# A six-layer decoder in one kernel: cross attention weights loaded during the scan, a new order for its first batch, and the two heads of a pair placed on halves of the TensorE array

## The chip, the cores and the metric

The kernel runs on one core of a Trainium2 chip. The metric is the device time of one execution in microseconds (us), lower is better. A profiled execution gives the span from its first to its last instruction and every engine's instructions: TensorE (PE, with its weight loads as PEld), VectorE (DVE), ScalarE (ACT), GpSimd (POOL) and the DMA queue of SyncE (SP).

## The reference, cut to what matters

Six sublayers work on x (8 sequences of 256 tokens, width 128, float32), each as `x = x + f(layernorm(x))`: a Mamba block, a cross attention, a mixture of experts, a channel attention, a correlation attention and a quantized feed-forward. The change touches the first three.

```
# Mamba, 256 channels, 64 states: one recurrence for each channel and state
h = h * exp(delta * A) + (delta * u) * B_t ;  y_t = sum over states of h * C_t
# cross attention, 16 heads of width 64; the context has 77 text, 16 image, 163 audio rows
sim = (q k_text^T + q rel_k[dist]) / 8 ;  out = softmax(sim) (v_text + rel_v[dist])
out += softmax(q k_image^T / 8) v_image * (tanh(alpha) + 1)
out += softmax(q k_audio^T / 8) v_audio * (tanh(beta) + 1) ;  out = out Wo + bo
# experts: one shared, 7 routed, the two best of each token, weighed by their shares
```

## The kernel before

The stages run one after another (the list STAGES in decoder), each with its own buffers, and each ends with a barrier. Inside a stage every engine has its own program, and semaphores order them; an engine runs its instructions in program order.

**mamba_stage.** The tokens are cut into four quarters of 512. For each quarter and each of the 64 states, POOL multiplies by a row of B that SP has fetched to all partitions (`fetch`, four buffers), ACT makes the decays, DVE runs the scan (L516), PE turns the state (`turn_state`, L620), ACT weighs it, and PE adds it up (`add_up`, L629 and L631). At the start of every quarter the PE program holds a written-out order in which the first `add_up` calls come late, because in quarters 1 to 3 the output of the quarter before still passes through the same banks; then a loop of `turn_state(n)`, `add_up(n - 1)` follows.

**cross_attention_stage.** It has a setup, then eight batches, then a closing part. In the setup SP loads all weights; the image and audio rows of the context ("far") are projected for all batches at once (`project_far`, five steps); q for the first 92 positions of all batches ("near") is computed pair of heads by pair (L1159) and turned into the relative scores `rel` (L1213); and batch 0 is projected in seven steps (`project`: 0 turns the context, 1 and 2 are q, 3 and 4 are k, 5 and 6 are v). Setup products pass through the two banks `pj`, of which ACT copies one and DVE the other.

In a batch, PE's step n computes the scores of head n (L1239, and the relative part at L1242), projects one step of the next batch at some n (AT_HEAD), turns the attention of head n - 3 (L1254) and multiplies head n - 4 by v (L1269). DVE takes maxima (L1074), reciprocals (L1081, L1083) and copies the turned attention (L1095, L1097); ACT does the exponentials (L971) and copies outputs (L984); POOL normalizes (L883).

Heads come in pairs of 64 + 64 partitions of q and k. For one head, the scores use the whole array: POOL writes a copy of the pair's q in which the other head's half is zero (`stage_q`, L867), and PE multiplies 128 rows by it. In the product with v all 128 columns of the pair are computed, and ACT copies half of them for each head (L984, twice a pair).

**experts_stage.** After routing, POOL scatters all token rows to DRAM in order of expert (L1426), SP reads them back in groups of 256 (`rows`, L1397), and POOL fetches the weights of each group (`fetch_weights`, L1420, 768 KB each): the first during the scatter, the next three right after it.

Of the kernel before, what the change touches and what calls it, by code (L numbers as in the profile page):

```python
# [17 lines left out]
P = 128  # L18
# [108 lines left out]
def mamba_stage(nc, io, x_res):  # L127
# [18 lines left out]
    with ExitStack() as ctx:  # L146
# [25 lines left out]
        work = [sb(f"work{i}", [P, B * PADDED]) for i in range(4)]  # L172
# [45 lines left out]
        b_stored = [sem("b_stored0"), sem("b_stored1")]  # L218
        b_loaded = [sem(f"b_loaded{i}") for i in range(B_DEEP)]
# [29 lines left out]
        def _(sp):  # L249
# [304 lines left out]
        def _(pe):  # L554
# [112 lines left out]
            for quarter in range(QUARTERS):  # L667
                n0 = quarter * NS
                turn_state(n0, 0)
# [28 lines left out]
def cross_attention_stage(nc, io, x_res):  # L698
# [21 lines left out]
    Q_DEEP = 8  # L720

    with ExitStack() as ctx:
# [6 lines left out]
        weights = sb("weights", [P, 7, INNER])  # L729
# [21 lines left out]
        q_z = sb("q_z", [P, Q_DEEP, L])  # L751
        one_half = sb("one_half", [P, 2])
# [22 lines left out]
        y_bank = banks[:, 6, 0:L]  # L775

        loaded, kv_loaded = sem("loaded"), sem("kv_loaded")
# [16 lines left out]
        half_marked, q_staged = sem("half_marked"), sem("q_staged")  # L794
# [9 lines left out]
        LOADS = [(ident, "ident"), (w_o, "c_wo"), (bias_o, "c_bo"), (rel_k, "c_rel_k"),  # L804
# [7 lines left out]
        FAR_AT = {0: 0, 2: 1, 4: 2, 6: 3}  # L812
# [13 lines left out]
        def _(sp):  # L826
            sp.dma_start(w_q, io["c_weights"][:, 0, :]).then_inc(loaded, 16)
            for dst, src in LOADS:
                sp.dma_start(dst[:], io[src]).then_inc(loaded, 16)
            sp.dma_start(far_in, io["c_ctx"][:, 0::2, :]).then_inc(far_loaded, 16)  # L830
            sp.dma_start(weights[:, 1:7, :], io["c_weights"][:, 1:7, :]).then_inc(kv_loaded, 16)

            def load(b, slot, last=False):
                for c in range(2):
                    after(sp, pj_done[c], (b - 1) * UNITS + 1)
                sp.dma_start(ctx_in[:], io["c_ctx"][:, bass.ds(2 * b, 2), :]).then_inc(ctx_loaded, 16)
# [17 lines left out]
        def _(pool):  # L854
            norm_rsqrt(nc, pool, norm)
            pool.wait_ge(norm.xn_ready, 4)
            pool.wait_ge(loaded, 16 * (len(LOADS) + 1))
# [7 lines left out]
            def stage_q(slot, n):  # L865

# [4 lines left out]
            for c in range(2):  # L871
                pool.wait_ge(pj_copied[c], 3)
            for n in range(Q_DEEP):
                stage_q(0, n)
# [1632 lines left out]
```

## Time and profile before

| | |
|---|---|
| median of 3 runs | 1857.43 us (1853.43 to 1858.12) |
| the profiled execution | 1854.45 us, span 1852.7 us |
| Mamba before the scan | to 84 us |
| the scan and its end | 84 to 771.4 us |
| cross attention, setup | 771.4 to 841.9 us |
| cross attention, eight batches | 841.9 to 1271.6 us |
| cross attention, closing part | 1271.6 to 1312 us |
| experts | 1312 to 1530 us |
| the other three layers | 1530 to 1852.7 us |

In timeline rows the numbers are start, duration, engine, line, operation, output<-input, stationary rows*columns and moving partitions x elements; in brackets stands the idle time before and what ended it. A float32 matmul appears as two passes, each with a weight load. Recorded ends of matmuls overlap the next matmul's start, so spacing is read from starts.

### The profile page before, as it was taken

What the parts mean: (1) busy time and instruction counts of PE and PEld (TensorE: products, weight loads), DVE (VectorE), ACT (ScalarE), POOL (GpSimd) and SP (SyncE); (2) the same over time, 40 slices, a digit from 0 to 9 for tenths busy, and PEclk for the clock granted to TensorE, in tenths of its full rate; (3) what the DMA queues carried; (4) which work ended last, traced back from release to release, by engine and by line L of the source; (5) the groups of instructions that cost most, each with busy time, mean ns of one, the idle gap of its engine ahead of it and who ended that gap; (6) DMA issues with size and microseconds to landing.
All of it is one profiled execution on the core that took longest, in us unless ns stands there. A gap on an engine that the chain in (4) does not pass through costs nothing. (4 is left out here: it accounts for less than half of the span.)

```text
span 1852.7 us, 33870 instructions
## 1 busy us (share of the span) xinstructions
PE 1640.7 (89%) x9006; PEld 1200.1 (65%) x9008; DVE 1322.5 (71%) x2249; ACT 1298.0 (70%) x4096; POOL 1086.2 (59%) x1226
## 2 busy tenths in 40 slices
PE   5599999999999999789999999999689966999724
PEld 2456566666655666458888888878458964788613
DVE  6889989998998999636666666674423334676677
ACT  4699989998999899537777777773312225998323
POOL 1189988997999799406555565573173533332124
PEclk9599999999999999899999999999799987999855
DMA  1133323332333233310000000010224544232000
GB/s 43 40 95 104 106 92 100 104 107 86 103 107 102 85 104 106 122 55 4 9 9 9 6 4 8 6 40 2 88 94 158 201 139 106 66 86 57 22 19 23
DMA packets 75773, 130.47 MB, mean 70 GB/s; under 512 B 11027, under 2 KB 33691, under 8 KB 75275
## 3 DMA queue, kind: packets, MB, share of 16 engines
q1 hardware_dynamic: 70056, 106.81, 19.2%
q0 software_dynamic: 5600, 22.30, 3.5%
q8 instruction: 48, 0.79, 0.2%
q14 instruction: 69, 0.57, 0.1%
HBM read 117.69 MB, written 14.29 MB: 71 GB/s over the span
## 5 line engine op out<-in xcount | busy, mean ns | idle before, releaser
L292 POOL TENSOR_TENSOR m_work<-m_du,m_b_rows 128x1024 f32<-128x1024 f32 x256 | 600.4, 2366 | 135.6 <-DVE m_work L516 70.9
L516 DVE TENSOR_TENSOR_SCAN m_work<-m_banks,m_work 128x1024 f32<-128x1024 f32 x256 | 578.6, 2284 | 19.8 <-ACT m_banks L378 8.3
L378 ACT ACTIVATE m_banks<-m_delta,m_a_neg 128x510 f32<-128x510 f32 x512 | 363.0, 806 | 1.2 <-DVE m_work L516 1.2
L620 PEld LDWEIGHTS m_banks<-m_ident,m_work 128*128 128x128 f32 x2048 | 224.9, 142 | 145.2 <-DVE m_work L516 98.9
L620 PE MATMUL m_banks<-m_ident,m_work 128*128 128x128 f32 x2048 | 278.6, 279 | 22.2 <-DVE m_work L516 18.4
L971 ACT ACTIVATE c_e_b<-c_banks,c_nmax 128x77 f32<-128x77 f32 (+2 forms) x768 | 243.4, 342 | 72.8 <-DVE c_nmax L1074 71.9
L883 POOL TENSOR_TENSOR c_e_b<-c_e_b,c_z_inv 128x154 f32<-128x154 f32 (+2 forms) x384 | 170.2, 474 | 160.4 <-DVE c_z_inv L1083 158.4
L629 PE MATMUL m_banks<-m_hc,m_ident 128*128 128x512 f32 x512 | 263.3, 596 | 0.4
L394 ACT ACTIVATE m_hc<-m_banks,m_c_cols 128x256 f32<-128x256 f32 x512 | 244.2, 592 | 0.0
L389 ACT ACTIVATE m_hc<-m_banks,m_c_cols 128x256 f32<-128x256 f32 x388 | 196.1, 580 | 24.1 <-PE m_banks L620 24.1
L631 PE MATMUL m_banks<-m_hc,m_ident 128*128 128x512 f32 (+1 forms) x512 | 209.1, 490 | 0.0
L631 PEld LDWEIGHTS m_banks<-m_hc,m_ident 128*128 128x128 f32 x512 | 97.6, 191 | 122.9 <-issue 122.9
L971 ACT ACTIVATION_READ_ACCUMULATOR c_e_b<-c_banks,c_nmax 128x1 f32 x768 | 164.7, 215 | 0.0
L1074 DVE TENSOR_REDUCE c_nmax<-c_banks 128x2 f32<-128x154 f32 (+2 forms) x384 | 104.7, 329 | 71.2 <-PE c_banks L1242 70.4
L1956 PE MATMUL h_banks<-h_e_b,h_q_heads 128*128 128x256 f32 x512 | 133.6, 385 | 1.9 <-POOL h_q_heads L1825 1.9
L1269 PE MATMUL c_banks<-c_at_b,c_v_b 128*128 128x256 f32 x512 | 133.1, 382 | 1.4 <-DVE c_at_b L1097 0.8
L1895 DVE TENSOR_REDUCE h_nmax<-h_banks 128x2 f32<-128x512 f32 x128 | 88.2, 691 | 55.1 <-PE h_banks L1966 55.1
L1859 ACT ACTIVATE h_e_b<-h_banks,h_nmax 128x256 f32<-128x256 f32 x256 | 119.1, 472 | 9.8 <-DVE h_nmax L1895 2.0
L1956 PEld LDWEIGHTS h_banks<-h_e_b,h_q_heads 128*128 128x128 f32 x512 | 88.7, 193 | 11.5 <-POOL h_q_heads L1825 2.2
L1269 PEld LDWEIGHTS c_banks<-c_at_b,c_v_b 128*128 128x128 f32 x512 | 87.2, 190 | 11.9 <-DVE c_at_b L1097 5.1
L1825 POOL TENSOR_TENSOR h_q_heads<-h_q_t,h_z_inv 128x16 f32<-128x16 f32 x128 | 28.1, 220 | 105.9 <-PE h_banks L1956 76.6
L1097 DVE COPY c_at_b<-c_banks 128x512 f32<-128x512 f32 x128 | 86.6, 676 | 0.0
(399 smaller groups left out, 2788.2 us busy)
## 6 DMA issues: line engine op xcount, KB each, us to landing
m_b_rows<-m_b_scratch SPq DMA_DIRECT2D x256, 256.0 KB, 3.1
h_v_stack<-h_piece_scratch SPq DMA_DIRECT2D x48, 96.0 KB
h_k_stack<-h_piece_scratch SPq DMA_DIRECT2D x144, 32.0 KB
c_weights<-in_c_weights SPq DMA_DIRECT2D x1, 3072.0 KB, 12.2
h_piece_scratch<-h_pieces SPq DMA_DIRECT2D x8, 384.0 KB, 2.8
e_x_sorted<-in_e_fill SPq DMA_DIRECT2D x1, 2838.0 KB
e_rows<-e_x_sorted SPq DMA_DIRECT2D x22, 129.0 KB, 3.0
e_y_back<-e_y_pairs SPq DMA_DIRECT2D x8, 256.0 KB, 4.8
```

Of the source, the lines that this page charges most:

```text
L292: nc.gpsimd.tensor_tensor(bx[slot % 2].rearrange("p (k n) -> p k n", k=CT), du[:, :, cols], over_k(b_rows[:, slot, :]), ALU.mult).then_inc ...
L378: ins = nc.scalar.activation(time(decay[slot % 2])[:, 2 * k:2 * k + 2, 1:], time(delta[:, k, cols])[:, :, 1:], ACT.Exp, scale=a_neg[:, k, ...
L389: ins = nc.scalar.activation(hc[:, slot, i * DI:(i + 1) * DI], turned_block(i), ACT.Identity, scale=c_col(quarter, i, j))
L394: ins = nc.scalar.activation(hc[:, slot, i * DI:(i + 1) * DI], turned_block(i), ACT.Identity, scale=c_col(quarter, i, j))
L516: nc.vector.tensor_tensor_scan(state[slot], decay[slot], bx[slot], 0.0, ALU.mult, ALU.add)\
L620: ins = nc.tensor.transpose(turned_block(i)[:, k * P:(k + 1) * P], state[slot % 2][:, k * QUARTER + i * P:k * QUARTER + (i + 1) * P], iden ...
L629: nc.tensor.matmul(banks[:, y_bank, :], ident[:], hc[:, slot, 0:2 * DI], start=start, stop=stop)
L631: nc.tensor.matmul(banks[:, y_bank + 1, 0:width], ident[:], hc[:, slot, 2 * DI:2 * DI + width], start=start, stop=stop).then_inc(summed, 1)
L883: ins = nc.gpsimd.tensor_tensor(e_b[:, n % DEEP, :, k0:k1], e_b[:, n % DEEP, :, k0:k1], bcast(z_inv[:, n % DEEP, :, seg], k1 - k0), ALU.mult)
L971: ins = nc.scalar.activation(e_b[:, n % DEEP, a, k0:k1], s_bank[n % 2][:, a, k0:k1], ACT.Exp, bias=nmax[:, n % DEEP, a, seg:seg + 1], accu ...
L1269: ins = nc.tensor.matmul(o_bank[pair % 2][:, m % 2, :], v[:, kt, pair * P:(pair + 1) * P], at_b[:, m % 2, kt, :], start=(kt == 0), stop=(k ...
L1956: ins = nc.tensor.matmul(y_bank[b % 2], q_heads[:, a, m, :], e_b[:, n % DEEP, a, :], start=(m == 0 and a == 0), stop=(m == H - 1 and a == 1))
```

## The change

1. The cross attention's weights get a buffer of their own, made before both stages (two of Mamba's work buffers lie in it until the scan begins). SP loads them in seven pieces of 512 KB during the scan's second quarter, between the rows of B.
2. In the scan's first quarter PE goes straight into the regular order.
3. The cross attention's setup is reordered: the context is loaded first; batch 0's context, k and v are projected together with the far steps (FIRST_STEPS), then near q on four banks, then batch 0's q. The bias addition on POOL and two small DVE operations come later.
4. `stage_q` goes. Scores are computed for two heads at a time, each with 64 rows of the array and a bank of its own (three score banks in the order BANK_OF). The product with v is computed for two heads at a time, each with 64 columns, into one bank, which ACT copies with one instruction a pair.
5. In the experts, the second to fourth weight fetch wait until the second group of rows has landed.

```diff
 # mamba_stage, SP, each quarter
-                steps(nc.sync, fetch, quarter, B_DEEP, B_DEEP)
+                for j in range(NS):
+                    fetch(quarter, j, quarter * NS + j, j % B_DEEP)
+                    if quarter == 1 and j % 8 == 4 and j // 8 < 7:
+                        i = j // 8
+                        if i == 0:
+                            sp.wait_ge(scan_setup, 1)
+                        sp.dma_start(c_weights[:, i, :], io["c_weights"][:, i, :]).then_inc(c_loaded, 16)
 # mamba_stage, PE
+                if quarter == 0:
+                    for j in range(8):
+                        turn_state(j, j % HC_DEEP, first=(j == 1))
+                        if j > 0:
+                            add_up(j - 1, (j - 1) % HC_DEEP, start=(j == 1))
...
 # cross_attention_stage, banks
-        s_bank = [banks[:, 2 + i, :].rearrange("p (a n) -> p a n", a=2) for i in range(2)]
+        near_bank = [pj, [banks[:, 2, :], banks[:, 3, :]]]
+        s_bank = [banks[:, i, :].rearrange("p (a n) -> p a n", a=2) for i in (2, 3, 6)]
-        o_bank = [banks[:, 6 + i, :].rearrange("p (a n) -> p a n", a=2) for i in range(2)]
+        o_bank, y_bank = banks[:, 7, 0:L], banks[:, 7, L:2 * L]
+        FIRST_STEPS = (0, 3, 4, 5, 6, 1, 2)
+    BANK_OF = (0, 1, 2, 0, 1, 2, 0, 1, 2, 0, 1, 2, 0, 1, 0, 2)
 # SP
-            sp.dma_start(w_q, io["c_weights"][:, 0, :]).then_inc(loaded, 16)
+            sp.dma_start(far_in, io["c_ctx"][:, 0::2, :]).then_inc(far_loaded, 16)
+            sp.dma_start(ident[:], io["ident"]).then_inc(far_loaded, 16)
+            sp.dma_start(ctx_in[:], io["c_ctx"][:, 0:2, :]).then_inc(ctx_loaded, 16)
...
-            sp.dma_start(weights[:, 1:7, :], io["c_weights"][:, 1:7, :]).then_inc(kv_loaded, 16)
 # POOL, ahead of the bias addition L858
-            pool.wait_ge(norm.xn_ready, 4)
+            pool.wait_ge(xnt_ready, 4)
 # POOL, each head
-                    if n + Q_DEEP < H:
-                        stage_q(slot, n + Q_DEEP)
...
 # ACT, output copy of a pair
-                        for a in range(2):
-                            half = slice(a * DH, (a + 1) * DH)
-                            ins = nc.scalar.activation(o_b[half, pair, :], o_bank[pair % 2][half, a, :], ACT.Copy)
-                        ins.then_inc(o_copied, 1)
+                        nc.scalar.activation(o_b[:, pair, :], o_bank, ACT.Copy).then_inc(o_copied, 1)
 # PE, setup (after the far context is turned)
+            project(0, 0, 0)
+            for t in range(TILES):
...
+                if t == 11:
+                    project_far(0)
+            for place in range(1, 5):
+                project(0, FIRST_STEPS[place], place)
+                project_far(place)
+            pe.wait_ge(xnt_ready, 4)
...
+                    nc.tensor.matmul(near_bank[pair % 2][c][:, 0:4 * NEAR], w_q[:, pair * P:(pair + 1) * P],
...
+            for place in (5, 6):
+                project(0, FIRST_STEPS[place], place)
 # PE, scores in a batch
-                    if n < H:
-                        pe.wait_ge(q_staged, b * H + (n + 1))
+                    if n < H and n % 2 == 0:
                         after(pe, exp_done, b * H + (n - 1))
                         for a in range(2):
-                            ins = nc.tensor.matmul(s_bank[n % 2][:, a, :], q_z[:, n % Q_DEEP, a * P:(a + 1) * P],
-                                                   k[:, n // 2, :], start=(a == 0), stop=(a == 1),
+                            for par in range(2):
+                                half = slice(par * DH, (par + 1) * DH)
+                                nc.tensor.matmul(s_bank[BANK_OF[n + par]][:, a, :], q_of[slot][half, n // 2, a * P:(a + 1) * P],
+                                                 k[half, n // 2, :], start=(a == 0), stop=(a == 1), skip_group_check=True)
+                        for m in range(n, n + 2):
+                            nc.tensor.matmul(s_bank[BANK_OF[m]][0:NEAR, 0, 0:TEXT], rel_b[:, slot, m, :],
...
 # PE, product with v
-                    if n > LAG:
+                    if n > LAG and (n - LAG) % 2 == 0:
                         m = n - LAG - 1
+                        pair = m // 2
                         pe.wait_ge(t_copied, b * H + (m + 1))
+                        after(pe, o_copied, b * PAIRS + (pair - 0))
...
                         for kt in range(2):
-                            ins = nc.tensor.matmul(o_bank[pair % 2][:, m % 2, :], v[:, kt, pair * P:(pair + 1) * P],
-                                                   at_b[:, m % 2, kt, :], start=(kt == 0), stop=(kt == 1))
-                        ins.then_inc(out_done, 1)
+                            for par in range(2):
+                                half = slice(par * DH, (par + 1) * DH)
+                                ins = nc.tensor.matmul(o_bank[half, :],
+                                                       v[:, kt, pair * P + par * DH:pair * P + (par + 1) * DH],
+                                                       at_b[:, par, kt, :], start=(kt == 0), stop=(kt == 1))
+                        ins.then_inc(out_done, 2)
 # experts_stage, POOL, after the scatter
+            pool.wait_ge(row_loaded[1], 16)
             for i in range(1, W_RING):
                 fetch_weights(i)
```

## Rows read from the trace of the kernel before

**Rows 1.** Windows: length, PE, PEld, DVE, ACT, POOL busy (instructions), PE clock, DMA, GB/s
```profile
841.90:1271.60 429.70, 412.75 (x2422) 353.45 (x2422) 283.56 (x973) 320.38 (x1727) 265.13 (x637) 1.00 0.03 10
```

**Rows 2.** Timeline of DVE in the scan's start and after it.
```profile
96.70 4.50 DVE L516 TENSOR_TENSOR_SCAN m_work<-m_banks,m_work 128x1024 f32<-128x1024 f32 x2
...
116.83 4.47 DVE L516 TENSOR_TENSOR_SCAN m_work<-m_banks,m_work 128x1024 f32<-128x1024 f32 x2
...
121.81 4.56 DVE L516 TENSOR_TENSOR_SCAN m_work<-m_banks,m_work 128x1024 f32<-128x1024 f32 x2
```

**Rows 3.** DMA issues: number, KB each, median us from issue to landing.
```profile
m_b_rows<-m_b_scratch SPq DMA_DIRECT2D x256, 256.0 KB, 3.1
...
e_rows<-e_x_sorted SPq DMA_DIRECT2D x22, 129.0 KB, 3.0
...
c_weights<-in_c_weights SPq DMA_DIRECT2D x1, 512.0 KB, 3.5
...
e_w_routed<-in_e_routed,e_w_row POOLq DMA_INDIRECT x22, 5.1
```

**Rows 4.** Timeline of the cross attention's setup.
```profile
783.06 4.52 POOL L858 TENSOR_TENSOR x_res<-x_res,c_bias_o 128x2048 f32<-128x2048 f32 x1 [1.30 <-DVE c_q_b L115]
...
783.43 4.25 DVE L1009 TENSOR_SCALAR c_rel_k<-c_rel_k 128x168 f32<-128x168 f32 x1
...
790.20 3.15 PE L1143 MATMUL c_banks<-c_at_b,c_weights 128*128 128x128 f32 x16 [3.11 <-DVE c_xn_t L1014]
...
803.48 1.40 PE L1159 MATMUL c_banks<-c_xn_t,c_weights 128*128 128x368 f32 x4
...
826.92 12.94 PE L1213 MATMUL c_banks<-c_near,c_rel_k 64*77 64x64 f32 x368
...
841.99 1.91 PE L1239 MATMUL c_banks<-c_k_b,c_q_z 128*128 128x256 f32 x4 [2.13 <-POOL c_q_z L867]
```

**Rows 5.** Timeline of the fourth batch: steps with and without a projection.
```profile
1022.62 1.94 PE L1181 MATMUL c_banks<-c_xn_t,c_weights 128*128 x8
...
1025.69 1.03 PE L1239 MATMUL c_banks<-c_near,c_q_z 128*128 128x256 f32 x4
1026.56 0.31 PE L1242 MATMUL c_banks<-c_ident,c_rel_b 77*92 77x77 f32 x2
1026.71 0.60 PE L1254 MATMUL c_banks<-c_ident,c_e_b 128*128 128x128 f32 x4
1027.15 1.03 PE L1269 MATMUL c_banks<-c_at_b,c_v_b 128*128 128x256 f32 x4
```

**Rows 6.** Timeline of DVE for one head, in the same batch.
```profile
1026.91 0.82 DVE L1074 TENSOR_REDUCE c_nmax<-c_banks 128x2 f32<-128x154 f32 x3 [0.32 <-PE c_banks L1242]
1027.64 0.18 DVE L1081 RECIPROCAL c_z_inv<-c_z_sum 128x6 f32<-128x6 f32 x1
...
1028.22 0.68 DVE L1097 COPY c_at_b<-c_banks 128x512 f32<-128x512 f32 x1
```

**Rows 7.** Timeline: first score matmuls of two batches; windows: ACT, two heads' exponentials.
```profile
1004.87 1.03 PE L1239 MATMUL c_banks<-c_near,c_q_z 128*128 128x256 f32 x4
...
1059.50 1.05 PE L1239 MATMUL c_banks<-c_k_b,c_q_z 128*128 128x256 f32 x4
...
1007.10:1010.88 3.78, 3.78 (x24) 1.00 0.09 35
```

**Rows 8.** Timeline of PE where the closing part begins, by two windows.
```profile
1275.38 0.28 PE L1224 MATMUL c_banks<-c_w_o,c_o_b 128*128 128x128 f32 x1
1275.59 0.32 PE L1283 MATMUL c_banks<-c_rel,c_weights 77*64 77x64 f32 x2
...
1275.59 22.35 PE L1283 MATMUL c_banks<-c_rel,c_weights 77*64 77x64 f32 x368
```

**Rows 9.** Timelines of SP and of PE where the experts' groups begin.
```profile
1383.84 15.39 SPq L1397 DMA_DIRECT2D e_rows<-e_x_sorted  x6
...
1391.38 0.69 PE L1671 MATMUL e_banks<-e_ident,e_rows 128*128 128x128 f32 x2 [2.40 <-DMA e_rows<-e_x_sorted]
```

More of the change, by code:

```diff
@@ L668, in _ @@
                 n0 = quarter * NS
+                if quarter == 0:
[3 more added lines that the diff above has]
+                            add_up(j - 1, (j - 1) % HC_DEEP, start=(j == 1))
+                    with nc.tensor.Fori(8, NS - HC_DEEP + 1, HC_DEEP) as j:
+                        for i in range(HC_DEEP):
+                            pe_step(quarter, j + i, j + (n0 + i), i)
+                    continue
                 turn_state(n0, 0)
@@ L885, in body @@
                     ins.then_inc(normed, 1)
-                    if n + Q_DEEP < H:
-                        stage_q(slot, n + Q_DEEP)
-                    elif not last:
-                        stage_q(1 - slot, n + Q_DEEP - H)
                     if not last:
@@ L922, in keep_far, with copy_projected @@
                 ins.then_inc(far_kept, 1)
-            for pair in range(PAIRS):
-                if pair in FAR_AT:
-                    keep_far(FAR_AT[pair])
-                act.wait_ge(near_q, 2 * pair + 1)
-                nc.scalar.activation(
-                    near[:, :, :].rearrange("p i (b a) -> p b a i", a=PAIRS)[:, 0:B // 2, pair, :],
-                    pj[0][:, 0:4 * NEAR].rearrange("p (b i) -> p b i", b=4), ACT.Copy, scale=DH ** -0.5)\
-                    .then_inc(near_copied[0], 1)
-            keep_far(4)
-            def copy_projected(b, slot, step):
-                act.wait_ge(pj_done[0], b * UNITS + (step + 1))
+            def copy_projected(b, slot, step, place=None):
+                act.wait_ge(pj_done[0], b * UNITS + ((step if place is None else place) + 1))
                 i = (step - 1) % 2
@@ L950, in copy_projected @@
                 ins.then_inc(pj_copied[0], 1)
-            for step in range(UNITS):
-                copy_projected(0, 0, step)
+            for place, step in enumerate(FIRST_STEPS[0:5]):
+                copy_projected(0, 0, step, place)
+                keep_far(place)
+            act.wait_ge(loaded, 16 * len(LOADS))
+            nc.scalar.activation(factor[:], factor[:], ACT.Tanh).then_inc(act_setup, 1)
+            for pair in range(PAIRS):
+                act.wait_ge(near_q, 2 * pair + 1)
+                nc.scalar.activation(
+                    near[:, :, :].rearrange("p i (b a) -> p b a i", a=PAIRS)[:, 0:B // 2, pair, :],
+                    near_bank[pair % 2][0][:, 0:4 * NEAR].rearrange("p (b i) -> p b i", b=4), ACT.Copy, scale=DH ** -0.5)\
+                    .then_inc(near_copied[0], 1)
+            for place in (5, 6):
+                copy_projected(0, 0, FIRST_STEPS[place], place)
             for g, (i0, i1) in enumerate(NEAR_GROUPS):
@@ L1152, in project_far, with project @@
                 ins.then_inc(far_done, 1)
-            for pair in range(PAIRS):
-                if pair in FAR_AT:
-                    project_far(FAR_AT[pair])
-                for c in range(2):
-                    after(pe, near_copied[c], pair)
-                    nc.tensor.matmul(pj[c][:, 0:4 * NEAR], w_q[:, pair * P:(pair + 1) * P],
-                                     xb[:, 4 * c:4 * c + 4, 0:NEAR], start=True, stop=True).then_inc(near_q, 1)
-            project_far(4)
-            def project(b, step):
+            def project(b, step, place=None):
                 units = b * UNITS
+                place = step if place is None else place
                 i = (step - 1) % 2
@@ L1172, in project @@
                 for c in range(2):
-                    after(pe, pj_copied[c], units + step)
-                    if isinstance(b, int) and b == 0 and step == 0:
+                    after(pe, pj_copied[c], units + place)
+                    if isinstance(b, int) and b == 0 and step == 1:
                         pe.wait_ge(near_copied[c], PAIRS)
```

134 lines of the change are left out of this document (61 added, 73 removed).

## The prediction

> **What bounds the kernel now.** I read the page first: it shows PE busiest, but over six layers with different limits, so the stages of the table above were read one at a time with windows and timelines. The scan takes 687 us and its loop is not touched; what the change can win lies in five places.
>
> In the eight batches of the cross attention PE is busy for 412.75 of 429.70 us at full clock, ACT for 320.38 and DVE for 283.56 [rows 1]. The timeline of a head says the same: scores, relative part, turn and product with v follow each other without a gap, 1025.69 to 1026.56 to 1026.71 to 1027.15, and a recorded 1.03 takes 0.86 until the next start, so a head costs 0.87 + 0.15 + 0.44 + 0.86 = 2.32 us [rows 5]. A batch takes 1059.50 - 1004.87 = 54.6 us [rows 7], of which 16 x 2.32 = 37.1 are heads. Of these, scores and products with v (27.7) are the ones whose arrays are half used.
>
> **How far two heads go side by side.** Rows already there show halves of the array. Split by rows, 368 passes of 64 columns take 12.94 us at L1213, 35 ns each [rows 4]; a full pass of 256 columns takes 215 ns [rows 5], so 64 columns alone should take 54. Two run at once. Split by columns, 368 passes of 64 columns take 22.35 us at L1283, 61 ns each [rows 8]: no gain at all by the rate. But the first two of them start together, at 1275.59 [rows 8], and their moving operand `rel[:, par::2, i]` picks every 184th number, while `at_b` in the new product is contiguous. So the price of the product for a pair lies between 4 x 0.215 = 0.86 us (side by side) and 8 x 0.215 = 1.72 (one after the other, as today); at L1283's rate a column would cost even more, 8 x 256 x 0.95 ns = 1.94. I take 0.86 for the operand's sake and keep 1.94 as the other end.
>
> The Trainium skill, TensorE: Matmul & The Clock Gate (Part 3, measured speedup) gives 2.38 times for three column tiles at once; an estimate by that figure puts the product of a pair near the lower end, and the rate of L1283 here does not agree.
>
> Changing from the full array to a half costs something too. In a run of equal matmuls the next starts 0.17 us before the recorded end (1.03 against 0.86). From L1224 to L1283 the record ends at 1275.66 and the next starts at 1275.59, 0.07 before it [rows 8]: 0.10 is lost. A pair has three such changes (into the scores, out of them, into the product).
>
> **The batches.** PE's own work for a pair falls from 4.64 to 4.64 - 0.87 - 0.86 + 0.30 = 3.2 us, 11.4 a batch and 91 over eight: the most that could come. But the order of waits now closes a loop. The scores of pair n wait for the exponential of head n - 2 and stand on PE behind the product of pair n - 4, n - 3; this waits for DVE's copy of head n - 3, and DVE makes that copy only after the maximum of head n, that is, after the same scores. Without a projection: from scores to maximum 1.22 [rows 5, 6], plus 0.20 for two changes of mode; maximum 0.80; from the reciprocal's start to the copy's end 1028.90 - 1027.64 = 1.26 [rows 6]; product 0.86, with 0.10 to start it; change 0.10. Sum 4.54, against 4.64 now. PE idles for more than 1 us in it.
>
> With a projection of q (a record of 1.94 less 0.17 is 1.77 [rows 5]) between scores and turn, the copy waits for the turn: 1.4 + 0.2 to the projection's start, 1.77, turn with its tail 0.6, copy 0.85, product 0.96, change 0.10: 5.7 to 5.9, against 4.64 + 1.77 = 6.4 now. Going through a batch so:
> - n = 0: the pair's scores cost 1.45 instead of 2 x 1.02 ahead of the output projection, 0.4 won; n = 2: scores, maximum and two exponentials' half of 3.78 [rows 7], 1.42 + 0.80 + 1.9 = 4.2, 0.1 won.
> - n = 4 and 6 (q): 0.7 each. n = 8: the k projection (about 2.0) comes after the first turn, beside DVE's work; PE's own 1.45 + 0.44 + 2.0 + 0.44 + 0.96 + 0.10 = 5.4 sets it, against 6.65: 1.3 won. n = 10: DVE still holds the k copies and the maximum comes 0.45 late, 5.0 against 4.64: 0.35 lost. n = 12 (k): 6.05 against 6.65, 0.6 won.
> - n = 14 to the next batch: 4.95 to the product of heads 10 and 11; a v step 1.72 and a turn 0.44 to 7.1; then the last v step waits to 8.9 for DVE, where maximum 15, two reciprocals and the copies of 12 and 13 stand ahead of the first v copy; 0.86, turn, product to 11.2; the copy of 14 waits for that product (`at_b` holds one pair), then a v copy and the copy of 15, 2.6; product and change to 14.9. Now 54.6 less the other steps is 13.3: 1.6 lost.
>
> Won 2.0 a batch, and half a microsecond in the last one, which projects nothing: 14.5 for eight. POOL loses its copies of q and ACT half its output copies; neither stands in the loop, so they count nothing.
>
> Bounds: if the loop were looser than I read it, the floor is PE's 91; if the product gains nothing, 0.86 a pair come back 64 times (55), and at L1283's rate 1.08 (69).
>
> **Setup of the cross attention.** Before, its first weights multiply at 790.20, after all x has been turned and copied, and the first score matmul starts at 841.99 [rows 4]. After, the weights are there, and the context comes first. The norm ends at about 783.0, where POOL's L858 is released [rows 4]. PE does far step 0 (3.15) and the last four turns (0.85) by 787.0; eight steps, four of projection and four far, of about 1.85 (each some 2000 columns, as q's 1.77) end at 801.8; near q takes 8 x 1.23 (a record of 1.40 less 0.17 [rows 4]) on twice the banks, so that the copies hide: 811.6; two q steps with two waits for copies, 4.3: 815.9; L1213 12.94; then 1.6 of the 2.13 wait for POOL, since q needs no copy: 830.4. One thing is against it: POOL's L858 (783.06 + 4.52 = 787.58) and DVE's L1009, which ends at 787.68 after 4.25 us [rows 4], show a DVE operation from SBUF to SBUF held while POOL runs; L858 now runs from 787.5 beside DVE's copy of the image keys, which can be held to 792: 2.0. That gives 832.4, 9.6 us won; I take 10. Bounds: 14 without the hold and with fewer waits, 6 if each of the eight steps waits half a microsecond for its copy.
>
> **The scan's first quarter.** From 96.70 to 116.83 six scans take 20.13 us, while two take 4.98 in the regular order [rows 2], so 20.13 - 14.94 = 5.2 are lost there. The regular order should lose one at most: 4 won, 3 to 5 the bounds. The weights' pieces on SP's queue cost nothing as long as a row of B is in time: it is asked for three steps of 2.5 ahead, and 3.5 for a piece of 512 KB plus 3.1 for the row behind it [rows 3] is 6.6 of 7.5. The Fori on SP becomes plain code, off every path.
>
> **Experts.** SP asks for the first rows at 1383.84, and PE has the second group's, which it turns ahead of all else, at 1391.38 [rows 9]: both land beside three weight fetches. In the median rows take 3.0 [rows 3], with the second issue 0.5 later 1387.4: 4 won. The fetches then start at 1387.4 and the first takes 5.1 [rows 3] and some 1 to issue: 1393.5. Group 0's first part is 16 passes of 256 columns, 3.4 at 0.215 and twice that at half clock, say 5 from 1388, so group 1 asks for it at 1393. Bounds: 0, when it comes 4 late, to 4.
>
> **Sum.** 1854.45 - 14.5 - 10 - 4 - 4 = 1822. The profiled execution lies 3.0 below the median, so for a median 1823 to 1825; I say 1823.
>
> **The rivals.**
> - *Each change of mode empties the array.* Then the whole tail of 0.17 and a weight load of 0.1 are paid instead of 0.10: 0.17 more, three times a pair, 64 pairs: 33 in all if every change is on the loop, 13 if only the tail is. 1836 to 1856. For it: the order alternates modes as no part of the kernel does now. Against: the 0.10 above. The Trainium skill, TensorEngine Tiling (Array Packing), Tiling Modes, Key Properties, says that a change of the tiling mode drains the engine; at the change in rows 8 less than the tail is lost.
> - *The two products do not run side by side* (the one on the other side). The place is L1269's line, the price 55 to 69: 1878 to 1892, slower. It decides from the point where a pair's product costs (1857.4 - 1823) / 64 = 0.54 more than assumed, 1.4 us. For it: L1283's 61 ns a pass. Against: its common starts and its stride.
> - *The loop is looser:* DVE runs ahead because the maximum of head n is ready while exponentials run (ACT takes 320 of 430 us). Then half of the gap between 14.5 and 91 could come: 1785 to 1800.
> - *A weight piece delays a row of B*, or the setup gives half back: up to 2 us for each of seven pieces: 1837.
>
> **How the numbers follow.** Forecast 0.55 (1823, own range 1808 to 1838); array emptied 0.12; no products side by side 0.13; looser loop 0.14; late rows or setup 0.06. The range takes the forecast, the looser loop and the emptied array: 1790 to 1858, with 0.13 above and some 0.05 below left out. What a measurement here can tell from no change is 0.3%, 5.6 us. Faster: 0.55 + 0.14 + 0.06 + 0.09 of the emptied array = 0.84; the same 0.03, the emptied array's upper end; slower 0.13.
>
> **What would show it.** A batch of 52 to 53 us from first scores to first scores, with PE idle between turns and products; four score passes of a pair in 0.86 us, starts in twos; the same at the product (1.72 or more there is the second rival); first score matmul of batch 0 some 10 us sooner after the scan; the scans of the first quarter 5 us a pair from the start; PE at group 0 of the experts 4 us sooner. The prediction is wrong if the batches change by more than 4 us each, which only the loop or the products can do.

## The result, and the profile after

The changed kernel takes 1843.89 us (median, 1839.68 to 1845.55) against 1854.36 of the kernel before on the same chip: ratio 0.9932, 95% interval 0.9919 to 0.9944. The profiled execution took 1841.39 us, 13.1 less than that of before; its span is 1839.3, 13.4 less. The direction was as forecast, but the gain, 10.5 us, is under a third of the 34 that were forecast (1857.4 to 1823).

Taken stage by stage from the two spans:

| stage | before, us | after, us | won | forecast |
|---|---|---|---|---|
| start to the scan's last add into x_res | 772.06 | 770.77 | 1.3 | 4 |
| from there to the first score matmul | 69.9 | 58.0 | 11.9 | 10 |
| first score matmul to the last output projection (eight batches) | 429.6 | 434.8 | -5.2 | 14.5 |
| SP's first request for rows to the last group's turn (experts) | 116.8 | 112.9 | 3.9 | 4 |
| all else | | | 1.5 | 0 |

So two of the four parts came, the scan gave a third of its part, and the largest, the batches, turned into a loss. Batches are numbered 0 to 7, so the second batch is batch 1. A step goes from one pair's first score pass to the next pair's; the tail is a batch's last step, from the scores of heads 14 and 15 to the next batch's first scores. The windows of the eight batches after (from first scores to first scores; columns as in [rows 1]) show where the loss lies:

```profile
828.75:882.75 54.00, 43.83 (x283) 29.95 (x283) 34.14 (x122) 36.48 (x208) 24.49 (x64) 0.91 0.01 4
882.75:934.75 52.00, 44.05 (x316) 31.22 (x314) 34.56 (x123) 36.87 (x209) 24.48 (x64) 1.00 0.03 8
934.75:990.26 55.51, 45.72 (x316) 32.44 (x314) 35.14 (x123) 37.00 (x209) 24.48 (x64) 0.97 0.03 8
990.26:1046.19 55.93, 46.08 (x316) 32.65 (x314) 35.01 (x123) 37.10 (x209) 24.49 (x64) 0.96 0.03 7
1046.19:1102.81 56.62, 46.83 (x316) 33.10 (x314) 35.14 (x123) 37.00 (x209) 24.48 (x64) 0.95 0.03 7
1102.81:1158.33 55.52, 45.83 (x316) 32.58 (x314) 35.02 (x123) 37.09 (x209) 24.49 (x64) 0.96 0.02 7
1158.33:1214.83 56.50, 48.55 (x317) 34.73 (x315) 34.57 (x123) 36.87 (x209) 24.49 (x64) 0.91 0.07 20
1214.83:1263.54 48.71, 36.18 (x258) 24.06 (x256) 36.38 (x113) 34.34 (x201) 35.65 (x62) 0.93 0.07 21
```

The column to read is the granted clock. The second batch had 1.00 and took 52.0 us, 0.6 less than the forecast 52.6 (54.6 less 2.0). The others had 0.91 to 0.97 and took up to 56.6. Before, the eight batches together had 1.00 [rows 1]. The five runs of the changed kernel differ the same way: 1839.68 and 1841.39 us at a mean granted clock of 0.932, 1843.89 and 1845.02 at 0.929, 1845.55 at 0.927.

The side-by-side part itself works. PE's timeline for a pair in the second batch, and the page's group of the product:

```profile
920.24 1.14 PE L1239 MATMUL c_banks<-c_near 64*128 64x256 f32 x8
921.30 0.55 PE L1242 MATMUL c_banks<-c_ident,c_rel_b 77*92 77x77 f32 x4
921.69 1.31 PE L1255 MATMUL c_banks<-c_ident,c_e_b 128*128 128x128 f32 x8
923.85 1.08 PE L1271 MATMUL c_banks<-c_at_b,c_v_b 128*64 128x256 f32 x8 [0.85 <-DVE c_at_b L1092]
924.87 1.12 PE L1169 MATMUL c_banks<-c_weights,c_ctx_t 128*128 128x512 f32 x2
```
```profile
L1271 PE MATMUL c_banks<-c_at_b,c_v_b 128*64 128x256 f32 x512 | 71.0, 399 | 52.5 <-DVE c_at_b L1092 50.4
```

Eight score passes take 1.06 to the next start and the eight of the product 1.02, where 8 x 0.215 = 1.72 would be one after the other: four pass times and some 0.16 to 0.20 on top. The product reads 71.0 us busy, but it has 52.5 us of idle time ahead of it, nearly all for DVE's copy of the turned weights. That idle is the loop of waits that the forecast wrote down. What the forecast left out is what the idle does to PE. Here is PE at the seam of the third and the fourth batch, first the timeline, then windows of 2 us:

```profile
986.62 0.66 PE L1255 MATMUL c_banks<-c_ident,c_e_b 128*128 128x128 f32 x4
989.25 1.08 PE L1271 MATMUL c_banks<-c_at_b,c_v_b 128*64 128x256 f32 x8 [1.97 <-DVE c_at_b L1092]
990.26 1.83 PE L1239 MATMUL c_banks<-c_near 64*128 64x256 f32 x8
992.02 0.89 PE L1242 MATMUL c_banks<-c_ident,c_rel_b 77*92 77x77 f32 x4
992.71 4.54 PE L1223 MATMUL c_banks<-c_w_o,c_o_b 128*128 128x128 f32 x32
997.18 1.14 PE L1239 MATMUL c_banks<-c_near 64*128 64x256 f32 x8
```
```profile
987.00:989.00 2.00, 0.28 (x3) 0.04 (x1) 2.00 (x5) 0.12 (x1) 0.00 (x0) 1.00 0.00 0
989.00:991.00 2.00, 1.75 (x12) 1.14 (x14) 0.12 (x1) 0.38 (x1) 0.00 (x0) 0.89 0.00 0
991.00:993.00 2.00, 2.00 (x11) 1.32 (x8) 0.26 (x2) 0.00 (x0) 0.00 (x0) 0.50 0.30 82
993.00:995.00 2.00, 2.00 (x15) 2.00 (x15) 1.28 (x6) 1.33 (x9) 0.00 (x0) 0.76 0.06 23
```

PE waits 1.97 us for DVE ahead of the last product. Right behind it the granted clock falls from 1.00 (2.4 GHz) to 0.50 (1.2 GHz), the scores take 1.83 instead of 1.14, the output projection is stretched too, and the next scores start 6.92 us after the first, where the second batch needed 5.36. The other place is ahead of the scores of heads 4 and 5, in the third batch from 942.38 to 944.66:

```profile
944.66 1.13 PE L1239 MATMUL c_banks<-c_k_b,c_q_b 64*128 64x256 f32 x8 [2.28 <-ACT c_e_b L970]
945.72 0.55 PE L1242 MATMUL c_banks<-c_ident,c_rel_b 77*92 77x77 f32 x4
946.11 3.62 PE L1158 MATMUL c_banks<-c_xn_t,c_weights 128*128 x8
```

The projection takes 3.62 us instead of the second batch's 1.94, and the step 8.05 instead of 5.77; of that difference 0.6 remains where the clock stays at 1.00 (experiment 4), so 1.7 is the fall. Not every such stretch has one: in the second batch PE idled 2.12 us at the same place, and the clock stayed at 1.00.

Setup, scan and experts after, by timelines; they answer to [rows 4], [rows 2] and [rows 9]:

```profile
785.05 4.51 POOL L875 TENSOR_TENSOR x_res<-x_res,c_bias_o 128x2048 f32<-128x2048 f32 x1 [4.58 <-DVE c_xn_t L1027]
786.64 3.00 DVE L1015 COPY c_k_b<-c_k_ip 128x128 f32<-128x128 f32 x1
...
828.75 1.13 PE L1239 MATMUL c_banks<-c_k_b,c_q_b 64*128 64x256 f32 x8 [1.66 <-POOL c_rel_b L880]
```
```profile
98.43 4.46 DVE L526 TENSOR_TENSOR_SCAN m_work<-m_banks,m_work 128x1024 f32<-128x1024 f32 x2
...
103.77 4.46 DVE L526 TENSOR_TENSOR_SCAN m_work<-m_banks,m_work 128x1024 f32<-128x1024 f32 x2
...
108.92 4.47 DVE L526 TENSOR_TENSOR_SCAN m_work<-m_banks,m_work 128x1024 f32<-128x1024 f32 x2
```
```profile
1377.83 1.11 PE L1675 MATMUL e_banks<-e_ident,e_rows 128*128 128x128 f32 x4 [5.58 <-DMA e_rows<-e_x_sorted]
1379.08 5.69 PE L1686 MATMUL e_banks<-e_rows_t,e_w_routed 128*128 128x256 f32 x16
```

The experts' rows of both groups are now turned together, at 1377.83, 2.4 us after SP asked for the first at 1375.40; before, the second group's came 7.5 us after.

### The profile page after: what moved, and what is told of

The parts are those of the page before. It is cut to its first block and busy times, and to the rows that moved or that the text cites. A ratio compares the mean times of both kernels' runs of the same rounds, so it can differ in the third digit from the quotient of the medians.

```text
span 1839.3 us, 32736 instructions
## 1 busy us (share of the span) xinstructions
PE 1578.3 (86%) x9006; PEld 1092.5 (59%) x9008; DVE 1317.3 (72%) x2246; ACT 1269.9 (69%) x4032; POOL 1026.4 (56%) x1098
## 5 line engine op out<-in xcount | busy, mean ns | idle before, releaser
L302 POOL TENSOR_TENSOR m_work<-m_du,m_b_rows 128x1024 f32<-128x1024 f32 x256 | 599.2, 2361 | 135.4 <-DVE m_work L526 69.9
L970 ACT ACTIVATION_READ_ACCUMULATOR c_e_b<-c_banks,c_nmax 128x1 f32 x768 | 172.4, 226 | 0.0
L1069 DVE TENSOR_REDUCE c_nmax<-c_banks 128x2 f32<-128x154 f32 (+2 forms) x384 | 103.4, 326 | 54.6 <-PE c_banks L1242 53.1
L1271 PE MATMUL c_banks<-c_at_b,c_v_b 128*64 128x256 f32 x512 | 71.0, 399 | 52.5 <-DVE c_at_b L1092 50.4
L1686 PE MATMUL e_banks<-e_rows_t,e_w_routed 128*128 128x256 f32 x352 | 81.7, 386 | 0.1
```

The source lines that it names most:

```text
L302: nc.gpsimd.tensor_tensor(bx[slot % 2].rearrange("p (k n) -> p k n", k=CT), du[:, :, cols], over_k(b_rows[:, slot, :]), ALU.mult).then_inc ...
L970: ins = nc.scalar.activation(e_b[:, n % DEEP, a, k0:k1], s_bank[BANK_OF[n]][:, a, k0:k1], ACT.Exp, bias=nmax[:, n % DEEP, a, seg:seg + 1], ...
```

## The experiments

Theory A: the batches' cycles are those of the forecast, but PE's idle stretches of 2 us bring the clock down, and that costs what the order won. Rival B: the time goes into a wait (a late transfer, changes between full and half array), and the clock only follows. Each ratio below is to the kernel before on the same chip, where its median was 1854.2 to 1855.7 us.

**1. Heads one at a time again, all else kept.** `q_z` and POOL's copies come back, with two score and two output banks:

```
-for a in range(2):
-    for par in range(2):
-        matmul(s_bank[BANK_OF[n + par]][:, a, :], q_of[slot][half, n // 2, a * P:(a + 1) * P], k[half, n // 2, :], ...)
+for a in range(2):
+    matmul(s_bank[n % 2][:, a, :], q_z[:, n % Q_DEEP, a * P:(a + 1) * P], k[:, n // 2, :], ...)
...
-matmul(o_bank[half, :], v[:, kt, pair * P + par * DH:...], at_b[:, par, kt, :], ...)
+matmul(o_bank[pair % 2][:, m % 2, :], v[:, kt, pair * P:(pair + 1) * P], at_b[:, m % 2, kt, :], ...)
```

> The changed kernel with its heads one at a time on the full array again (POOL's copies of q, two score banks, two output banks, as before); the setup, the scan's first quarter, the early weights and the experts' wait stay. If the side-by-side part lost what the rest won (theory A: the eight batches take 434.8 us instead of 429.6), the batches take 54.3 to 54.6 us at a clock of 1.00, the first scores come about 2.1 us later, because they wait for POOL's copies of q as they did before, and the whole takes 1841.4 - 434.8 + 429.6 + 2.1 = 1838. Rival: the side-by-side part pays and something else in the program gives it back (the closing part, the stages behind); then this is slower than the changed kernel, 1846 to 1853.

Measured: 1836.27 us, ratio 0.9897 (0.9884 to 0.9910). The first scores wait 2.13 us for POOL's copies of q, as before. The batches' window:

```profile
826.96:1259.01 432.05, 415.41 (x2423) 355.95 (x2423) 283.95 (x973) 319.87 (x1727) 264.35 (x637) 0.99 0.03 10
```

The whole is 7.6 us under the changed kernel by the medians and 4.1 in the profiled spans, of which the batches are 2.7; the scan ended 2.3 earlier, and the rest of the 7.6 was not located. So the part from which 14.5 us were expected costs time as placed, and the rival, that something else gives the gain back, falls. The batches are 2.4 above the 429.6 of before, and 2.0 of that lie in the third, which takes 56.6 instead of 54.6 us. Even with heads one at a time the clock fell behind one idle stretch there (PE's timeline, then a window):

```profile
945.97 1.10 PE L1266 MATMUL c_banks<-c_k_b,c_q_z 128*128 128x256 f32 x4 [1.79 <-ACT c_e_b L991]
...
948.00:950.00 2.00, 2.00 (x6) 1.56 (x5) 0.34 (x3) 1.88 (x13) 1.86 (x6) 0.50 0.00 0
```

**2. Passes that nobody reads, in PE's idle places.**

```
+def fill(bank, count):
+    for _ in range(count):
+        nc.tensor.matmul(bank, ident[:], w_o[:, 0:2, :], start=True, stop=True)
...
+if n == 4:
+    fill(banks[:, 5, 0:L], 8)      # ahead of the scores of heads 4 and 5
...
+if pair == PAIRS - 1:
+    fill(banks[:, 2, 0:L], 6)      # ahead of the last product
```

> The changed kernel with 14 matmuls more per batch whose results nobody reads: eight ahead of the scores of heads 4 and 5, six ahead of the last product. Both places are stretches in which PE idles about 2 us (942.38 to 944.66 and 987.28 to 989.25 in the changed kernel's trace), and eight passes of 0.215 us fill 1.7 us, six 1.3. Theory A, the clock: the second batch, at a granted clock of 1.00, took 52.0 us, as forecast, and the next five took 55.5 to 56.6 because the clock fell to 0.50 for 3 to 7 us behind such idle stretches. Then the clock stays at 1.00, batches take 52 to 53 us, and the whole 1820 to 1825. Rival B, waits: the batches lose their 3.5 to 4.6 us to a late transfer or to changes between full and half array, and the clock only follows. Then batches stay at 55 to 57, with the added passes up to 3 us longer, and the whole takes 1842 to 1865.

Measured: 1841.88 us, ratio 0.9930 (0.9918 to 0.9942): by the time and by batches of 55.4 us the case of rival B. But the clock stayed at 1.00 in the second to seventh batches (window of the third batch; then, in the second, PE's timeline ahead of the scores of heads 4 and 5):

```profile
934.39:989.87 55.48, 49.95 (x345) 36.44 (x343) 35.13 (x123) 36.92 (x209) 24.43 (x64) 1.00 0.03 8
```
```profile
887.86 3.62 PE L1229 MATMUL c_banks<-c_w_o,c_ident 128*128 128x256 f32 x16
891.41 1.14 PE L1245 MATMUL c_banks<-c_near 64*128 64x256 f32 x8
```

The expectation had the size of the passes wrong: one such matmul is two passes, so eight took 3.62 us where 2.1 were idle, and the scores of heads 4 and 5 came 5.66 us behind those of heads 2 and 3 instead of 4.39; the tail grew from 14.51 to 15.24 likewise. Whether the clock gave just what the filling took, or nothing, this run can't tell; the next two can.

**3. Only the six ahead of the last product.**

```
-if n == 4:
-    fill(banks[:, 5, 0:L], 8)
```

> The changed kernel with only the six added matmuls ahead of the last product of each batch. Theory A: the falls of the clock at the batches' starts (about 990, 1044, 1102 and 1156 us in the changed kernel) are gone, and the first step of a batch takes 5.35 us everywhere instead of up to 8.2; those in the step of heads 4 and 5 (about 946, 1058, 1171 and 1226) stay, since the idle stretch ahead of them is not filled. 7 to 10 us less than the changed kernel, 1831 to 1835. Rival B: nothing changes at the batches' starts, 1841 to 1848.

Measured: 1838.24 us, ratio 0.9910 (0.9891 to 0.9928). At the batches' starts the falls are gone: the first step takes 5.36 us in all of batches 1 to 7 (after: 5.36, 5.36, 6.92, 6.47, 6.92, 8.22, 5.36). In the step of heads 4 and 5, whose idle was not filled, they stay in some batches (7.46, 8.08 and 7.93 in batches 1 to 3; none in 4 to 6). Windows of both steps in batch 3:

```profile
992.28:997.64 5.36, 5.36 (x47) 4.86 (x46) 1.91 (x8) 3.23 (x20) 0.35 (x1) 1.00 0.17 42
1002.19:1010.12 7.93, 6.90 (x37) 5.07 (x37) 4.57 (x17) 4.61 (x27) 3.06 (x8) 0.78 0.00 0
```

So a fall belongs to the idle stretch ahead of it. The time misses the expectation by 3: the six matmuls are twelve passes and make the tail 15.24 instead of 14.51 (15.46 instead of 14.91 in the loop), 0.55 to 0.73 in each of seven batches.

**4. Half of the filling.**

```
-fill(banks[:, 5, 0:L], 8)
+fill(banks[:, 5, 0:L], 4)
...
-fill(banks[:, 2, 0:L], 6)
+fill(banks[:, 2, 0:L], 3)
```

> The run with fourteen added matmuls once more with half of them: four ahead of the scores of heads 4 and 5, three ahead of the last product. A matmul of 256 columns is two passes of 0.215 us here, so the first run held PE for 3.4 and 2.6 us where it idles 2.1 and 2.0, and pushed the scores and the product back by 1.3 and 0.75 us (5.66 instead of 4.39, 15.24 instead of 14.51). Half of it is 1.7 and 1.3 us and fits. Theory A, the clock: the steps keep their 4.4 and 14.5 us, the falls of the clock are as rare as with all of them, batches 1 and 6 take 52.0, batches 2 to 5 take 53.8: 1826, 1822 to 1830. Rival B: what the clock gave back was only hidden by the added passes' own length, and batches stay at 55 to 56: 1838 to 1844.

Measured: 1826.14 us, ratio 0.9841 (0.9827 to 0.9854), as theory A said. Windows of the second to the fourth batch, and PE's timeline at the product of heads 0 and 1 in the second and the third:

```profile
879.56:931.56 52.00, 47.09 (x330) 33.70 (x328) 34.57 (x123) 36.79 (x209) 24.42 (x64) 1.00 0.03 8
931.56:985.38 53.82, 47.07 (x330) 33.78 (x329) 35.13 (x123) 36.93 (x209) 24.43 (x64) 1.00 0.03 8
985.38:1039.11 53.73, 47.06 (x330) 33.84 (x329) 35.02 (x123) 37.02 (x209) 24.43 (x64) 1.00 0.03 8
```
```profile
894.07 1.08 PE L1279 MATMUL c_banks<-c_at_b,c_v_b 128*64 128x256 f32 x8 [0.50 <-DVE c_at_b L1092]
```
```profile
946.83 1.08 PE L1279 MATMUL c_banks<-c_at_b,c_v_b 128*64 128x256 f32 x8 [1.09 <-DVE c_at_b L1092]
```

PE does more work than in the changed kernel, 366.2 us instead of 357.1, and the eight batches take 420.6 instead of 434.8. Batch 1 takes the same 52.00 with and without the filling, so the added passes cost nothing, and the 14.2 us are the clock's. What stays open is why batches 2 to 5 take 1.8 more than batch 1 at the same clock. The two timelines show one place: the same product waits 0.50 us in batch 1 and 1.09 in batch 2. Batches 2 to 5 run in a loop; there the trace has register instructions on PE between the wait for the copy and the product, and one on DVE ahead of the copy. From the copy's end to the product's start it is 0.06 us in batch 1 and 0.54 in batch 2.

**5. No loop.**

```
-with engine.Fori(2, B - 3, 2) as b:
-    body(b, 0)
-    body(b + 1, 1)
+for b in range(2, B - 2):
+    body(b, b % 2)
```

> The changed kernel with batches 2 to 5 written out instead of run in a loop over two batches, so that no engine works out a count of a wait in a register. In the run with the fourteen added matmuls the clock stayed at 1.00 in every batch behind the first, and batches 2 to 5 still took 55.4 us where 1 and 6 took 54.0. Theory: the 1.4 us are register work between PE's waits and its product (0.5 us a pair at heads 4 and 5), on the path since PE waits. Then batches 2 to 5 take what 1 and 6 take at the same clock, 5 to 7 us less in all: 1834 to 1838. Rival: loops cost nothing, or longer code costs as much to fetch: 1840 to 1846.

Measured: 1826.01 us, ratio 0.9842 (0.9827 to 0.9857), 8 us below the range expected. Batches 2 to 5 take 52.0 where the clock is 1.00:

```profile
932.98:984.98 52.00, 44.07 (x317) 31.26 (x315) 34.55 (x123) 36.78 (x209) 24.43 (x64) 1.00 0.03 8
984.98:1038.65 53.67, 45.74 (x317) 32.54 (x315) 34.55 (x123) 36.79 (x209) 24.43 (x64) 0.97 0.03 8
```

With the loop went its register instructions: four times 1.8 is 7.2 us for them. The rest came because the clock fell less, once in a batch at most: the idle stretches are the same ones, a little shorter. Why batch 2 escaped and batch 3 did not, with the same idle ahead, the runs don't show.

**6. The order of waits itself**, one edit each and then together: the two v steps at heads 14 and 16 instead of 16 and 17 (`AT_HEAD = {2: 0, 4: 1, 6: 2, 9: 3, 12: 4, 14: 5, H: 6}`); each projection behind the turn and the product of its step, with DVE's copy of it behind the next maximum; the output projection in halves.

```
-if n in AT_HEAD and not last:
-    project(b + 1, AT_HEAD[n])
 if LAG <= n < H + LAG:              # turn
     ...
 if n > LAG and (n - LAG) % 2 == 0:  # product
     ...
+if n in AT_HEAD and not last:
+    project(b + 1, AT_HEAD[n])
...
-if n == 1 and not (isinstance(b, int) and b == 0):
-    project_out(b - 1)
+if n in (1, 2) and not (isinstance(b, int) and b == 0):
+    project_out(b - 1, (n - 1,))    # and add_y at n == 3
```

> The changed kernel with the two steps that project v one and two heads earlier (behind head 14's scores and behind head 15, instead of behind heads 15 and 16), nothing filled. From the scores of heads 14 and 15 to the next batch's first scores is 14.5 us, in which the last turns and the last product stand behind the v steps on PE and DVE. Theory: the v steps set that stretch; earlier ones shorten it by 2 to 3 us a batch, seven times, and the shorter idle stretch brings fewer falls of the clock as well: 1815 to 1828. Rival: exponentials and POOL's normalization of heads 14 and 15 set it; then the v steps only lengthen the step of head 14, and it takes 1841 to 1850.

Measured: 1826.58 us, ratio 0.9842 (0.9826 to 0.9858). In range, though by another way: the tail went from 14.51 only to 13.16, and the rest is the clock, which no longer falls at a batch's start (first step 5.36 in batches 1 to 7); in the step of heads 4 and 5 it still does.

> The changed kernel with each projection of a batch behind the turns (and the product) of its step instead of ahead of them, and DVE's copy of it behind the next maximum. Theory: in the steps with a projection the copy of the turned head waits for the turn, and the turn for the projection, so those cycles take 5.8 to 6.1 us instead of 4.4 to 4.7; with the turn first they take about 5.0. Five such steps a batch (three q and k steps at even heads win 0.8 to 1.0 each, the tail about 0.5): 3 us a batch, 7 batches, 1820 to 1828 with the falls of the clock as they are. Rival: the projection's 1.8 us only moves ahead of the next scores, and the cycle stays what it is: 1841 to 1846.

Measured: 1828.02 us, ratio 0.9852 (0.9837 to 0.9867). The two q steps and the second k step go from 5.77, 5.77 and 6.05 to 5.16, 5.16 and 5.43. The first k step, at head 9, now stands between a product and the next scores, and its step goes from 5.43 to 6.63. The shorter cycle leaves more idle elsewhere: batches 2 to 5 have a clock of 0.94 and take 54.3 to 54.4, while batch 1 has 1.00 and takes 50.4. These are of the profiled execution, which at 1821.32 was the shortest of the four.

> The changed kernel with the output projection of the batch before in two halves, one behind the first pair's scores and one behind the second pair's, so that PE has work in the 2.1 us in which it now waits ahead of the scores of heads 4 and 5. Theory A, the clock: the falls in the step of heads 4 and 5 end (three of seven batches show one there, 1.7 us and more each), and the two steps of heads 0 and 2 take 8.5 us instead of 9.75; falls behind the last product stay. 1828 to 1834. Rival: the maximum of head 3 comes later behind the projection, the steps take as long as now and the clock falls as now: 1840 to 1846.

Measured: 1830.56 us, ratio 0.9856 (0.9836 to 0.9876). The falls in the step of heads 4 and 5 are gone in all batches (5.77 to 6.37). Falls behind the last product stay, and in batches 1 to 6 the first two steps take 9.5 to 11.0 us, not 8.5; only batch 7, without a fall, takes 8.8.

> All four edits together: projections behind the turns, the projections of v one and two heads earlier, the output projection in halves, no loop. If the losses found so far add up: from the changed kernel's 1842, 15 less for v, 15 to 20 for the turns, 8 to 12 for the halves, 5 to 7 for the loop, of which the clock's falls, counted twice, give some 5 back: 1790 to 1803, with batches of 46 to 48 us and a clock of 1.00 behind the first batch. Rival: with PE's work unchanged and ACT's 37 us of a batch on the path, the waits move to ACT and the sum is half of that: 1805 to 1820.

Measured: 1798.21 us, ratio 0.9686 (0.9671 to 0.9701), in the range of the sum. Batches take 48.3 us where the clock is 1.00, and 49.9 in batches 2 and 6, where it still falls once. Then every projection at an even head:

> The kernel with all four edits, with its projections one a pair: at heads 2, 4, 6, 8, 10, 12 and 14 instead of 2, 4, 6, 9, 12, 14 and 16. There the step of head 8 takes 6.63 us, with the k projection behind the product and the next scores behind it, and the tail 11.82, with a v step between the turns of heads 13 and 14. Theory: each projection fills PE between the two turns of a pair, where it waits for DVE anyway, so every step with one takes 5.2 to 5.5 us and the tail 10.9 to 11.4: a batch of 46 to 47 instead of 48.3, 1783 to 1790. Rival: k and v at consecutive pairs find DVE and ACT still at the copies of the step before, and the steps of heads 8 to 12 take 5.8 to 6: 1794 to 1802.

Measured: 1784.75 us, ratio 0.9620 (0.9607 to 0.9633), the best of all, 3.2% under the changed kernel (1784.75 / 1843.89 = 0.968). The eight batches take 378.2 us, and batches 1 to 6 are alike, of which two:

```profile
877.70:924.65 46.95, 43.23 (x316) 31.16 (x314) 34.36 (x123) 36.76 (x209) 24.47 (x64) 1.00 0.03 9
924.65:971.60 46.95, 43.23 (x316) 31.16 (x314) 34.36 (x123) 36.76 (x209) 24.47 (x64) 1.00 0.03 9
```

PE is busy 43.2 of 47.0 us, and from batch 1 on the clock stays at 1.00 with nothing filled in. The steps with a projection take 5.2 to 5.4 as expected; the tail stayed at 11.82. Before, PE was busy 412.75 us in eight batches [rows 1], 51.6 each, so with heads one at a time this is out of reach.

**7. Without the experts' wait.**

```
-pool.wait_ge(row_loaded[1], 16)
 for i in range(1, W_RING):
     fetch_weights(i)
```

> The changed kernel without POOL's wait for the second group's rows ahead of the weight fetches, as it was before the change. In the changed kernel SP asks for rows at 1375.40 and PE has those of both groups at 1377.8 to 1378.9, 3.5 us later; before it was 7.5. If the wait is worth what the groups' ends show (12.3 us earlier, of which 8.4 are earlier already when SP asks), this takes 3.9 us longer: 1845 to 1847. Rival: the fetches that now start later cost as much further on, and it takes 1840 to 1843.

Measured: 1845.56 us, ratio 0.9953 (0.9934 to 0.9971). In its stage: SP's first request at 1372.59, the last group's turn at 1491.19, 118.6 us against 112.9 with the wait and 116.8 before. The wait is worth 4 to 6 us there. The profiled span is only 4.3 longer than the changed kernel's, because its scan ended 3.4 earlier; the medians differ by 1.7, less than either kernel's runs scatter.

## Why the prediction was right and wrong

**What failed is one assumption in *The batches*.** The step "PE idles for more than 1 us in it" counted idle at nothing, and took every duration from rows at a clock of 1.00. The batches were to win 14.5 us and lost 5.2, while the steps themselves came as forecast where the clock was full. The loop of before had that clock with PE busy in 412.75 of 429.70 us [rows 1]; the change takes 56 us of work out of PE (412.8 to 357.1), and leaves it idle at places where, in this order of its program, nothing else of PE's could go. None of the rivals and bounds had it. The warning stood in the trace of before, just behind PE's 2.13 us of idle at the loop's start [rows 4], in this window:

```profile
842.00:846.00 4.00, 3.97 (x12) 3.08 (x12) 0.82 (x3) 0.79 (x5) 3.04 (x7) 0.57 0.00 0
```

It should have been a rival of its own: 4 us at 0.57 are 1.7 us lost, and seven seams and seven idle stretches ahead of heads 4 and 5 at 1.7 each make, as an estimate, up to 24 us. Experiment 4 measured 14.2.

The Trainium skill, TensorE: Matmul & The Clock Gate, section Loop structure matters more than you think, says: "Whether your matmuls stay warm is determined by **your loop nest**". The runs agree: the same matmuls had 0.91 to 0.97 in six of the first seven batches as placed, with falls behind idle stretches of 1.97 and 2.28 us, and 1.00 from batch 1 on in the last order of experiment 6.

**A second size was missing:** the registers of the loop. Before, batches 2 to 5 took 54.6 where 1 and 6 took 54.35: 0.3, since PE was the bound. Once PE waits, the register instructions between wait and product stand on the path, 1.8 a batch.

The account of the batches: 434.8 measured, less 14.2 for the clock (experiment 4) and 7.2 for the registers (experiment 5), is 413.4, against 415.1 forecast (429.6 less 14.5). The two come from separate experiments; no run has both removed and nothing else.

**What held, point by point.** Second batch at full clock, step by step in the order of the text: 5.36; 4.39 (4.2 forecast); 5.77 twice (5.7 to 5.9); 5.43 (5.4); 4.71 (5.0); 6.05 (6.05); tail 14.51 (14.9). The wins listed there add up to 1.85 a batch, not 2.0, which changes nothing here. That the loop runs through maximum, copy and product is shown by experiment 6: with the projection moved out of it these steps go from 5.77 to 5.16 (about 5.0 expected). *Products not side by side* fell: 1.02 us a pair, below the 1.4 from which it would have decided. The 61 ns a pass of [rows 8] are thus no price of the half array; whether that operand's stride or something else of that line makes them was not tried. The estimate by the 2.38 times of the Trainium skill (TensorE: Matmul & The Clock Gate, Part 3, Measured speedup vs the span model), near the lower end, was the nearer one. *Each change empties the array* fell: from the scores to the relative part the next start lies 0.08 ahead of the recorded end, from the product 0.06, against 0.07 in [rows 8]. *The looser loop* fell: the product still idles for DVE's copy, and a batch at full clock takes 52.0, near the 52.6 of the tight loop. *A weight piece delays a row of B* fell too: the pieces landed in 4.8 us (median) instead of the 3.5 of the sum, but POOL waits for no row, and the second quarter's steps behind its start take 2.55 us each, as before.

**Setup: 11.9 instead of 10.** The hold was there: L1015, 0.21 us elsewhere, took 3.00 beside POOL's L875, and PE waited 1.15 us for the DVE copy behind it, where 2.0 were forecast. The rest was a little shorter than summed.

**Scan: 1.3 instead of 4.** The first quarter did as forecast: 160.9 us from the first scan to the 65th, against 164.7. Two things took it back. The scan began 0.9 later, within what the runs scatter (85.8 to 88.9). And at the start of the second quarter PE's four matmuls of L650 ran at a clock of 0.53, a gap of 6.65 us between two scans in place of 4.95:

```profile
256.70:260.30 3.60, 3.60 (x8) 1.55 (x7) 2.29 (x1) 3.33 (x8) 1.89 (x2) 0.53 0.43 126
```

Before, the same stretch had 1.00, and one of three quarters' starts had the long gap; in all twelve kernels with this change's scan two of three have it, the second quarter's always. Only one trace of before stands against these twelve, and what moved the fall there was not tried. It isn't a late row of B: POOL's next multiply, at 259.81, waits 1.71 us for DVE's scan and not for a row.

**Experts: 3.9 instead of 4,** by the step named: the rows of both groups were there 2.4 us after SP asked, where 3.6 were forecast, and without the wait the stage is 5.7 longer (experiment 7).

## What to carry to other kernels

Before taking work away from TensorE in a loop that it bounds, look for what will then idle, and price the idle with the clock: the windows' clock column behind any existing idle stretch shows the rate. Ask first whether the waits can be reordered so that the remaining work fills the gaps; here the halved matmuls, as placed, were 8 us behind heads one at a time (1843.9 against 1836.3, of which the batches show 2.7), and in an order that keeps PE busy, without the loop, they are 51 ahead of them (1784.8). A few passes in the idle places, sized from their recorded duration, are a cheap test that tells a clock loss from a wait.

## What was unexpected of the hardware

- The granted clock fell to 0.50 behind single idle stretches of 2.0 to 2.3 us, in a loop in which PE was busy 44 of 52 us. It did not fall behind each of them: ahead of 892.49, after 2.12 us, it stayed at 1.00. With heads one at a time it fell once behind 1.79 us (experiment 1), while the seam at 934.75, after 1.79 us too, had no fall.
- Two half-array matmuls of one product start within 0.01 us of each other: L1271's eight passes take 1.02 us, the time of four (0.86) and 0.16.
- Written-out batches were 1.8 us shorter than the same batches in a loop (53.8 in experiment 4, 52.0 in experiment 5, both at a clock of 1.00); the trace shows register instructions between a wait and the instruction that it holds.
